# Zero matmuls between the first terms of the projection, and two pieces of work at later row tiles

## The chip, the cores and the metric

The kernel runs on all 8 NeuronCores of one Trainium2 chip, one image of the batch on each, with no traffic between them. The metric is the device time of one launch in microseconds (us), that of the slowest core. The clock that matters here is TensorE's, which the profile shows as a granted share: 1.00 is 2.4 GHz, 0.50 is 1.2 GHz.

## What is computed

Two attention layers follow each other on an input of 8 x 512 x 32 x 32 (batch, channels, height, width), in float32. Cut to what matters (both layers have this form; they differ in their weights):

```
xn  = group_norm(x, 32 groups) * w + b
q, k, v = einsum('oc,bchw->bohw', wq | wk | wv, xn) + bias     # 8 heads of 64 channels, 1024 positions
p   = softmax((q^T k) / sqrt(64))                              # 1024 x 1024 for each head
a   = p @ v
x   = x + einsum('oc,bchw->bohw', wp, a) + bp
```

## The kernel before

Each engine runs a program of its own, written out by hand in one block each; semaphores (`s_...`) tie them together. TensorE has no float32 product at full rate, so most operands are held as a high part and a low part, and a product is the sum of three "terms" (high x high, low x high, high x low). Channels are in 4 blocks of 128 (`ct`), positions in 8 row tiles of 128 for each head.

**The start of the first layer.** While the input arrives by DMA, TensorE multiplies zeros: `warm_up(times)` (L876) issues that many 128x128 by 128x512 bf16 matmuls from the zeroed tile `v_third` into bank 3 of `ps_s`, which nobody reads. VectorE takes the statistics of channel block 0 and then 1 (`bn_stats`, `bn_aggr`, into `bn_mv`, L611 and L624). For each block `group_mean` (L861) and `group_spread` (L869) are matmuls with one column that average over a group; between them VectorE works out `g_dev` and `g_spread` (L630, L636). GpSimd, ScalarE and VectorE then form the high and low part of the normalised input `xn` and of the weights `wqk` and `wvp`.

The first projections are not done tile by tile but term by term as operands appear. `project_parts(ct, tiles, terms)` (L919) issues one matmul (L939) for each tile and term named; tile 0 goes to the bank `ps_qk`, tile 1 to `ps_t`, tiles 2 to 5 to the four banks of `ps_s`. Each first waits for the part of `xn` that it reads (`s_xhigh`, `s_xlow`) and for the part of the weight (`s_whigh`, `s_wlow`). The order of these calls is a list written by hand (L1066 on). In the first layer it begins with all three terms of tile 0, then `group_spread` of block 1, then the first term of tile 1, all terms of tile 2, and so on. After the list `project_v` (L914) makes the rest of V with 48 matmuls.

**The attention.** A loop over g = 0 to 63 takes one row tile of one head in each step; the same loop stands in every engine's program. In step g TensorE does `transpose(g-3)` (6 transposes, L980, into `ps_t`), `scores(g)` (4 matmuls, L963, into two banks of `ps_s`), then a piece of the next head's Q and K projection, or, near the end of a layer, a piece of the output projection (`project_out`, L1059), then every fourth step `probs_v_low` (L999 to L1010) and two steps later `probs_v_high` (L1020), which end in `ps_pv`. Which step has which piece of the output projection is the table `OUT_PIECE_AT` at the top: step: (output tile j, channel block ct), 3 matmuls each. Tile 0 gets three pieces, which are summed in `ps_qk`; the bank is then added to the residual in `xin` by VectorE in step `PARTIAL_AT` (L811), and only after that does the first piece of tile 1, in step 61, take the bank (it waits for `s_joined`).

In step g VectorE does, in this order: `out_sum` (L775, in the step after a `probs_v_high`: it joins two halves of `ps_pv`, one of which ScalarE has copied to `head_half`, L549), `probs_low(g-3)` (two subtractions, L756, that clear the two halves of `ps_t`), `row_inverse(g-1)` (L750, waits for ScalarE's exponential, L527), `row_max(g)` (L744, waits for `scores(g)`), and last, in step `PARTIAL_AT`, the sum into `xin`. `transpose(g)` may write `ps_t` only when `probs_low(g-1)` has read it: TensorE waits for `s_plow` (L975).

```
L65  OUT_PIECE_AT = {55: (0, 0), 57: (0, 1), 58: (0, 2), 61: (1, 0), 62: (1, 1), 63: (1, 2)}
L66  PARTIAL_AT = 59
```

With `PV_HIGH_AT`, steps 54, 58 and 62 have a `probs_v_high`; with `PV_LOW_AT`, steps 56 and 60 have a `probs_v_low`. So step 58 holds a piece of the output projection and, behind it, a `probs_v_high`, and step 59 holds only transposes and scores.

Of the kernel before, what the change touches and what calls it, by code (L numbers as in the profile page):

```python
# [63 lines left out]
OUT_TILES = ((0, 0), (1, 0), (2, 0), (0, 1), (1, 1), (2, 1), (3, 0), (3, 1))  # L64
OUT_DONE = [max(j for j, (o, _) in enumerate(OUT_TILES) if o == ct) + 1 for ct in range(CT)]  # L65

OUT_PIECE_AT = {55: (0, 0), 57: (0, 1), 58: (0, 2), 61: (1, 0), 62: (1, 1), 63: (1, 2)}
PARTIAL_AT = 59
TERMS = ((0, 0), (0, 1), (1, 0))
KD = 2  # L70
KP = QT - KD
# [12 lines left out]
def attention_blocks(nc, x, weights, small, consts, out):  # L84
    ctx = ExitStack()
    with ctx:
# [165 lines left out]
        def units_done(n, i):  # L252

            return UNITS * n + AHEAD + i + 1
# [347 lines left out]
        def _(dve):  # L602
# [66 lines left out]
            def weight_low(n, i):  # L669

                dve.wait_ge(s_whigh, units_done(n, i))
                if i == 0:

                    dve.wait_ge(s_wlow, units_done(n - 1, UNITS - 1))
                raw_i, high, low = raw[:, i % RAW, :], unit_parts(i)[:, 0, :].bitcast(F32), unit_parts(i)[:, 1, :]
                if USES[i][0] == "qk":

                    nc.vector.scalar_tensor_tensor(q_or_k(low, 0), q_or_k(raw_i, 0), SCALE, q_or_k(high, 0), ALU.mult,
                                                   ALU.subtract)
                    nc.vector.tensor_tensor(q_or_k(low, 1), q_or_k(raw_i, 1), q_or_k(high, 1), ALU.subtract).then_inc(s_wlow, 1)  # L680
                else:
                    nc.vector.tensor_tensor(low, raw_i, high, ALU.subtract).then_inc(s_wlow, 1)
# [40 lines left out]
            for n in range(N):  # L723
# [70 lines left out]
                for g in range(G + LAG):  # L794
# [11 lines left out]
                    if g in SPLIT_AT and (n < N - 1 or SPLIT_AT[g] < FIRST_NEXT):  # L806
                        weight_low(n, SPLIT_AT[g])
                    if g == PARTIAL_AT:

# [48 lines left out]
        def _(pe):  # L858
# [10 lines left out]
            def group_spread(m, ct):  # L869

                pe.wait_ge(s_spread, CT * m + ct + 1)
                nc.tensor.matmul(gn_bank(ct)[:, 1:2], gmat, g_spread[:, ct:ct + 1], start=True,
                                 stop=True).then_inc(s_gspread, 1)

            def warm_up(times):

                for _ in range(times):
                    nc.tensor.matmul(ps_s[:, 3, :], v_third[:, 4, :, :].rearrange("p t c -> p (t c)"),
                                     v_third[:, 0:4, :, :].rearrange("p h t c -> p (h t c)"), start=True, stop=True)
# [5 lines left out]
            group_mean(0, 0)  # L885
            warm_up(3)
            group_spread(0, 0)
            warm_up(10)
            group_mean(0, 1)

            for n in range(N):
# [26 lines left out]
                def project_parts(ct, tiles, terms=(0, 1, 2)):  # L918


                    for tile in tiles:
                        order = ((0, 0), (1, 0), (0, 1)) if tile < 2 else TERMS
                        for j in terms:
                            w, v = order[j]
                            weight = units_done(n - 1, FIRST_NEXT if tile < 2 else FIRST_V + ct)

                            pe.wait_ge(s_xlow if v else s_xhigh, parts_done(n, ct, tile if tile < 2 else 0))
                            pe.wait_ge(s_wlow if w else s_whigh, weight)
                            if tile < 2:
                                bank, left = qk_bank(tile), wqk[:, 0, w, P * ct:P * ct + P]  # L930
                                right = xn[:, v, ct, HALF * tile:HALF * tile + HALF]
                            else:
                                bank, left = v_bank(tile - 2), xn[:, v, ct, P * (tile - 2):P * (tile - 2) + P]
                                right = wvp[:, ct, w, :]
                            if ct == 0 and j == 0 and n:

                                pe.wait_ge(*((s_plow, 2 * G * n) if tile == 1 else
                                             (s_y, NP * (n - 1) + (2, None, 3, 6, 7, 8)[tile])))
                            last = nc.tensor.matmul(bank, left, right, start=ct == 0 and j == 0,  # L939
                                                    stop=ct == CT - 1 and j == 2)  # L940
                            if ct == CT - 1 and j == 2:
                                last.then_inc(s_qk if tile < 2 else s_v, 1)
# [123 lines left out]


                if n == 0:
                    project_parts(0, (0,))
                    group_spread(n, 1)  # L1070
                    project_parts(0, (1,), (0,))
                    project_parts(0, (2,))
                    project_parts(0, (3,), (0,))
                    project_parts(0, (1,), (2,))
                    project_parts(0, (3,), (1,))
                    project_parts(0, (4, 5), (0,))
                    project_parts(0, (5,), (1,))
                    group_mean(n, 2)
                    project_parts(0, (3,), (2,))
                    project_parts(0, (4,), (1,))  # L1080
                    project_parts(0, (5,), (2,))
                    project_parts(1, (0,), (0, 1))
                    project_parts(1, (2,), (0,))
                    group_spread(n, 2)
                    project_parts(0, (1,), (1,))
                    project_parts(0, (4,), (2,))
                    project_parts(1, (1,), (0, 1))
                    project_parts(1, (2,), (2,))
                    project_parts(1, (0,), (2,))
                    project_parts(1, (2,), (1,))  # L1090
                    group_mean(n, 3)
                    project_parts(1, (3, 4))
                    project_parts(1, (5,), (1, 2))
                    project_parts(2, (0,), (0,))
                    group_spread(n, 3)
                    project_parts(1, (1,), (2,))
                    project_parts(1, (5,), (0,))
                    project_parts(2, (0,), (1, 2))
                    project_parts(2, (1,))
                    project_parts(2, (2, 3, 4, 5), (0, 1))  # L1100
                    project_parts(3, (0,), (0, 1))
                    project_parts(2, (2, 3, 4, 5), (2,))
                    project_parts(3, (0,), (2,))
                    project_parts(3, (1,), (0, 1))
                    project_parts(3, (2,), (0, 1))
                    project_parts(3, (3, 4), (0,))
                    project_parts(3, (2,), (2,))
                    project_parts(3, (3,), (1, 2))
                    project_parts(3, (1,), (2,))
                    project_parts(3, (4,), (1, 2))  # L1110
                    project_parts(3, (5,))
                else:
                    project_parts(0, (0, 2), (0,))
                    project_parts(0, (0,), (2,))
                    project_parts(0, (1,))
                    project_parts(0, (2,), (2,))
                    project_parts(0, (3, 4), (0,))
                    project_parts(0, (3,), (1,))
                    group_mean(n, 2)
                    project_parts(1, (0,), (1,))  # L1120
                    project_parts(1, (3, 4), (0,))
                    group_spread(n, 2)
                    project_parts(0, (0, 2), (1,))
                    project_parts(0, (3,), (2,))
                    project_parts(1, (0,), (0, 2))
                    project_parts(1, (1,), (0, 1))
                    project_parts(1, (2,))
                    project_parts(0, (4,), (1, 2))
                    group_mean(n, 3)
                    project_parts(1, (3,), (1, 2))  # L1130
                    project_parts(1, (1,), (2,))
                    project_parts(1, (4,), (1, 2))
                    group_spread(n, 3)
                    project_parts(2, (0, 2))
                    project_parts(0, (5,))
                    project_parts(2, (4,))
                    project_parts(1, (5,))
                    project_parts(2, (1,))
                    project_parts(3, (0,), (0, 1))
                    project_parts(2, (5,))  # L1140
                    project_parts(3, (0,), (2,))
                    project_parts(2, (3,))
                    project_parts(3, (2, 1, 3, 4, 5))
# [4 lines left out]
                for g in range(G + LAG):  # L1148
# [6 lines left out]
                    if qk_piece(g):  # L1155
                        project_qk(*qk_piece(g))
                    if g in OUT_PIECE_AT:
                        j, ct = OUT_PIECE_AT[g]
                        project_out(j, PIECE * ct, PIECE * ct + PIECE)
# [74 lines left out]
```

## Time and profile before

| | us |
|---|---|
| median of 3 runs | 516.34 |
| lowest and highest of them | 515.42 and 583.21 |
| the profiled execution's own time | 517.34 |
| its span, first to last instruction, on core 5, the slowest | 515.0 |
| spans of the 8 cores | 510.9 to 515.0 |

| engine (core 5) | busy us | share of the span |
|---|---|---|
| TensorE (PE) matmuls | 501.3 | 97% |
| VectorE (DVE) | 405.1 | 79% |
| ScalarE (ACT) | 366.8 | 71% |
| GpSimd (POOL) | 361.4 | 70% |

The profile covers one execution and one core at a time; 517.34 - 515.0 = 2.34 us of the time lie outside the span. In a timeline a row begins with the start and the duration in us, then the engine, the line of the kernel, the operation, out<-in, the shape and how many instructions are merged (x). In brackets stands how long the engine was idle before it, and whose work ended the wait. Matmuls overlap, and their ends are modelled: a matmul can start a little before the modelled end of the one ahead.

### The profile page before, as it was taken

To read this page: it belongs to the slowest core of one execution; us is meant where nothing else is said; L and a number is where in the kernel's file an instruction comes from. 1 tells how busy PE (TensorE), PEld (TensorE's weight loads), DVE (VectorE), ACT (ScalarE), POOL (GpSimd) and SP (SyncE) were. 2 spreads that over 40 slices of the span, in tenths; PEclk is the share of its full clock that TensorE was granted. 3 is DMA by queue.
4 is the path that set the end of the run, shared out by engine and by line. 5 is a ranking of instruction groups with operands and counts; after the bars stand their busy time and mean duration, and the time that the engine had idled before them with its cause. 6 is when DMAs were issued, how large, how long until landed. Compare 5 with 4: busy or idle time off the path is not lost.

```text
span 515.0 us, 8676 instructions; the slowest of 8 cores (510.9 to 515.0 us)
## 1 busy us (share of the span) xinstructions
PE 501.3 (97%) x2689; PEld 380.9 (74%) x2689; DVE 405.1 (79%) x743; ACT 366.8 (71%) x705; POOL 361.4 (70%) x456
## 2 busy tenths in 40 slices
PE   7999899999999999999999999999999999999997
PEld 3688677777777777767777876777777777776775
DVE  3764889898999898985596378989898989988733
ACT  2364868888888888876244577888888888887730
POOL 1560878888888888888164167888879888888830
PEclk9799999999999999999999999999999999999999
DMA  7225565657576565622020546555575655552204
GB/s 225 93 60 127 102 131 113 134 114 135 133 139 138 128 130 124 133 42 49 4 62 21 123 112 124 112 124 104 128 135 133 135 105 122 113 112 45 42 20 163
DMA packets 91291, 55.25 MB, mean 107 GB/s; under 512 B 73072, under 2 KB 73200, under 8 KB 91248
## 3 DMA queue, kind: packets, MB, share of 16 engines
q1 hardware_dynamic: 90816, 54.29, 48.2%
q10 hardware_dynamic: 432, 0.42, 0.3%
q8 instruction: 22, 0.36, 0.3%
q14 instruction: 21, 0.17, 0.1%
HBM read 10.65 MB, written 2.10 MB: 25 GB/s over the span
## 4 chain that ended last, share of the span: by engine, by line
PE 85%; DVE 8%; ACT 2%; issue 1%; DMA 1%; POOL 1%; SPq 0%; POOLq 0%; ACTq 0%
PE ps_s L963 20%; PE ps_t L980 15%; PE ps_qk L903 13%; PE ps_pv L1020 9%; PE ps_s L1059 5%; PE ps_pv L999 5%; PE ps_s L914 4%; PE ps_s L939 4%; PE ps_pv L1010 3%; PE ps_pv L1005 3%; DVE neg_max L744 3%; PE ps_qk L1059 2%; DMA xin<-x 1%; ACT probs L527 1%; PE ps_t L939 1%
## 5 line engine op out<-in xcount | busy, mean ns | idle before, releaser
L389 POOL TENSOR_SCALAR probs<-probs,row_inv 128x1024 f32<-128x1024 f32 x128 | 143.8, 1123 | 62.9 <-DVE row_inv L750 56.6
L744 DVE TENSOR_REDUCE neg_max<-ps_s 128x1 f32<-128x1024 f32 x128 | 154.1, 1204 | 0.0
L527 ACT ACTIVATE probs<-ps_s,neg_max 128x1024 f32<-128x1024 f32 x128 | 143.4, 1120 | 10.1 <-DVE neg_max L744 7.3
L963 PE MATMUL ps_s<-k_lh,q_parts 128*128 128x512 f32 x512 | 149.0, 412 | 0.6 <-ACT probs L527 0.5
L756 DVE TENSOR_TENSOR probs_t_low<-ps_t,probs_t 128x384 f16<-128x384 f32 x256 | 129.5, 546 | 4.0 <-ACT probs_t L538 3.6
L538 ACT ACTIVATE probs_t<-ps_t 128x384 fp32r<-128x384 f32 x256 | 111.6, 489 | 25.8 <-PE ps_t L980 24.7
L980 PEld LDWEIGHTS ps_t<-cst,probs 128*128 128x128 f32 x768 | 90.1, 140 | 28.0 <-issue 6.0
L980 PE MATMUL ps_t<-cst,probs 128*128 128x128 f32 x768 | 106.0, 274 | 4.5 <-DVE probs_t_low L756 3.8
L963 PEld LDWEIGHTS ps_s<-k_lh,q_parts 128*128 128x128 f32 x512 | 86.9, 189 | 12.5 <-ACT probs L527 1.3
L404 POOL TENSOR_TENSOR pair<-probs,pair 128x256 f16<-128x256 f32 x128 | 87.0, 680 | 10.7
L903 PE MATMUL ps_qk<-xn,wqk 128*128 128x512 f32 x336 | 86.1, 391 | 0.0
L903 PEld LDWEIGHTS ps_qk<-xn,wqk 128*128 128x128 f32 x336 | 63.1, 188 | 14.4
L401 POOL TENSOR_SCALAR pair<-probs 128x256 f16<-128x256 f32 x128 | 54.4, 425 | 14.2 <-DMA pair_t<-pair 3.3
L423 POOL TENSOR_TENSOR va<-head_out,va 64x512 fp32r<-64x512 f32 x32 | 41.0, 1281 | 19.5 <-ACT va L558 17.3
L750 DVE RECIPROCAL row_inv<-row_sum 128x1 f32<-128x1 f32 x128 | 20.8, 162 | 40.3 <-ACT probs L527 40.0
L1020 PE MATMUL ps_pv<-probs_t,va 128*128 128x512 f32 x192 | 50.0, 395 | 0.0
L549 ACT ACTIVATE head_half<-ps_pv,par 64x512 f32<-64x512 f32 x32 | 21.9, 685 | 29.4 <-PE ps_pv L1020 29.4
L1020 PEld LDWEIGHTS ps_pv<-probs_t,va 128*128 128x128 f32 x192 | 36.1, 188 | 8.5
L1059 PE MATMUL ps_s<-va,wvp 128*128 128x512 f32 x150 | 37.8, 398 | 0.5 <-DVE xin L782 0.5
L775 DVE SCALAR_TENSOR_TENSOR head_out<-ps_pv,head_half 64x512 f32<-64x512 f32 x32 | 21.7, 680 | 19.7 <-ACT head_half L549 11.5
L493 ACT ACTIVATE qk_part<-ps_qk,qk_shift 128x512 fp32r<-128x512 f32 x30 | 20.7, 688 | 19.9 <-PE ps_qk L903 16.6
L1059 PEld LDWEIGHTS ps_s<-va,wvp 128*128 128x128 f32 x150 | 27.3, 188 | 6.9 <-DVE xin L782 1.3
(75 smaller groups left out, 515.9 us busy)
## 6 DMA issues: line engine op xcount, KB each, us to landing
k_lh<-qk_part SPq DMA_DIRECT2D x64, 128.0 KB, 2.3
q_parts<-qk_part SPq DMA_DIRECT2D x32, 256.0 KB, 3.1
q_parts<-qk_part SPq DMA_DIRECT2D x64, 128.0 KB, 3.2
raw<-weights SPq DMA_DIRECT2D x31, 256.0 KB, 3.3
pair_t<-pair SPq DMA_TRANSPOSE x128, 2.5
out<-xin SPq DMA_DIRECT2D x8, 256.0 KB, 2.3
xin<-x SPq DMA_DIRECT2D x3, 512.0 KB, 10.6
xin<-x SPq DMA_DIRECT2D x2, 256.0 KB, 6.8
```

The lines of the kernel that those rows point to most:

```text
L389: nc.gpsimd.tensor_scalar(probs[:, s, :], probs[:, s, :], row_inv[:, g % 4:g % 4 + 1], PROB_SCALE, ALU.mult, ALU.mult).then_inc(s_norm, 1)
L401: nc.gpsimd.tensor_scalar(pair[:, s, 0, :], probs[:, s, 0:CD], 1.0, 1.0, ALU.mult, ALU.mult).then_inc(s_pone, 1)
L404: nc.gpsimd.tensor_tensor(pair[:, s, 1, :], probs[:, s, 0:CD], pair[:, s, 0, :], ALU.subtract).then_inc(s_ptwo, 1)
L527: nc.scalar.activation(probs[:, g % LAG, :].rearrange("p (b n) -> p b n", b=2), ps_s[:, b:b + 2, :], ACT.Exp, bias=neg_max[:, g % 4:g % 4 ...
L538: nc.scalar.activation(probs_t[:, g // 4 % 2, KB * b:KB * b + KB, q:q + P], ps_t[:, b, 0:P * KB].rearrange("p (k q) -> p k q", k=KB), ACT. ...
L744: nc.vector.reduce_max(neg_max[:, g % 4:g % 4 + 1], ps_s[:, b:b + 2, :], AX.XY, negate=True).then_inc(s_max, 1)
L756: nc.vector.tensor_tensor(probs_t_low[:, g // 4 % 2, KB * b:KB * b + KB, q:q + P], ps_t[:, b, 0:P * KB].rearrange("p (k q) -> p k q", k=KB ...
L903: last = nc.tensor.matmul(ps_qk[:, :], wqk[:, h % 2, w, P * (j % CT):P * (j % CT) + P], xn[:, v, j % CT, HALF * k:HALF * k + HALF], start= ...
L963: last = nc.tensor.matmul(ps_s[:, b + k, :], q_parts[:, w, s, P * qt:P * qt + P], k_lh[:, s, HALF * k:HALF * k + HALF], start=w == 0, stop ...
L980: last = nc.tensor.transpose(ps_t[:, b, P * k:P * k + P], probs[:, g % LAG, P * c:P * c + P], ident)
L1020: last = nc.tensor.matmul(ps_pv[:, :], v_view[:, h, kt, :], probs_t[:, k % 2, kt, :], start=False, stop=kt == KP - 1)
L1059: mm = nc.tensor.matmul(bank, wvp[:, o, w, P * ct:P * ct + P], a_view[:, ct, v, HALF * k:HALF * k + HALF], start=i in firsts, stop=i in lasts)
```

## The change

Two things are altered, both in the order of work; nothing that is computed changes. First, on the first layer's start, the block of zero matmuls behind `group_spread(0, 0)` grows from 10 to 14, and four pairs of zero matmuls are put between projection terms: behind the first, the second and the third term of tile 0 and behind the first term of tile 1. Second, in both layers the third piece of output tile 0 is issued in step 59 in place of 58, and the sum of its bank into `xin` follows in step 60 in place of 59.

```
-OUT_PIECE_AT = {55: (0, 0), 57: (0, 1), 58: (0, 2), 61: (1, 0), 62: (1, 1), 63: (1, 2)}
-PARTIAL_AT = 59
+OUT_PIECE_AT = {55: (0, 0), 57: (0, 1), 59: (0, 2), 61: (1, 0), 62: (1, 1), 63: (1, 2)}
+PARTIAL_AT = 60
...
             group_mean(0, 0)
             warm_up(3)
             group_spread(0, 0)
-            warm_up(10)
+            warm_up(14)
             group_mean(0, 1)
...
                 if n == 0:
-                    project_parts(0, (0,))
+                    project_parts(0, (0,), (0,))
+                    warm_up(2)
+                    project_parts(0, (0,), (1,))
+                    warm_up(2)
+                    project_parts(0, (0,), (2,))
+                    warm_up(2)
                     group_spread(n, 1)
                     project_parts(0, (1,), (0,))
+                    warm_up(2)
                     project_parts(0, (2,))
```

TensorE at the start of the first layer, from `group_mean` of block 1 (L867) on; L878 are the zero matmuls, L939 with `ps_qk` the three terms of tile 0, L872 is `group_spread` of block 1:

```order
 L867 MATMUL ps_t<-bn_mv,cst 128x1
-L939 MATMUL ps_qk<-xn,wqk 128x512 x3
+L939 MATMUL ps_qk<-xn,wqk 128x512
+L878 MATMUL ps_s<-v_third 128x512 x2
+L939 MATMUL ps_qk<-xn,wqk 128x512
+L878 MATMUL ps_s<-v_third 128x512 x2
+L939 MATMUL ps_qk<-xn,wqk 128x512
+L878 MATMUL ps_s<-v_third 128x512 x2
 L872 MATMUL ps_t<-g_spread,cst 128x1
 L939 MATMUL ps_t<-xn,wqk 128x512
+L878 MATMUL ps_s<-v_third 128x512 x2
 L939 MATMUL ps_s<-wvp,xn 128x512 x4
```

Six zero matmuls now stand ahead of `group_spread` of block 1, and two ahead of the four matmuls of tiles 2 and 3.

TensorE from step 58 (the first two rows) to the transposes and scores of step 60 (the last two rows), the same in both layers; L1059 is the piece of the output projection, L1020 `probs_v_high`:

```order
 L980 MATMUL ps_t<-cst,probs 128x128 x6
 L963 MATMUL ps_s<-k_lh,q_parts 128x512 x4
-L1059 MATMUL ps_qk<-va,wvp 128x512 x3
-L1020 MATMUL ps_pv<-probs_t,va 128x512 x6
-L980 MATMUL ps_t<-cst,probs 128x128 x6
-L963 MATMUL ps_s<-k_lh,q_parts 128x512 x4
+L1020 MATMUL ps_pv<-probs_t,va 128x512 x6
+L980 MATMUL ps_t<-cst,probs 128x128 x6
+L963 MATMUL ps_s<-k_lh,q_parts 128x512 x4
+L1059 MATMUL ps_qk<-va,wvp 128x512 x3
 L980 MATMUL ps_t<-cst,probs 128x128 x6
 L963 MATMUL ps_s<-k_lh,q_parts 128x512 x4
```

The three matmuls are now behind the scores of step 59, directly ahead of the transposes of step 60.

VectorE from the inverse and the maximum of step 59 (the first two rows) on; L811 is the sum into `xin`, L756 `probs_low`:

```order
 L750 RECIPROCAL row_inv<-row_sum 128x1
 L744 TENSOR_REDUCE neg_max<-ps_s 128x1
+L756 TENSOR_TENSOR probs_t_low<-ps_t,probs_t 128x3x128 x2
+L750 RECIPROCAL row_inv<-row_sum 128x1
+L744 TENSOR_REDUCE neg_max<-ps_s 128x1
 L811 TENSOR_TENSOR xin<-ps_qk,xin 128x512
-L756 TENSOR_TENSOR probs_t_low<-ps_t,probs_t 128x3x128 x2
-L750 RECIPROCAL row_inv<-row_sum 128x1
-L744 TENSOR_REDUCE neg_max<-ps_s 128x1
 L756 TENSOR_TENSOR probs_t_low<-ps_t,probs_t 128x3x128 x2
 L750 RECIPROCAL row_inv<-row_sum 128x1
```

The sum now stands ahead of `probs_low` of step 61, no longer ahead of that of step 60.

## Rows read from the trace of the kernel before

**Rows 1.** The page, part 4: the chain that ended last, by engine

```profile
PE 85%; DVE 8%; ACT 2%; issue 1%; DMA 1%; POOL 1%; SPq 0%; POOLq 0%; ACTq 0%
```

**Rows 2.** Spans of the cores and their mean granted TensorE clock

```profile
core 1: 512.7 us, clock 1.000
core 2: 511.0 us, clock 0.997
core 5: 515.0 us, clock 0.992
```

**Rows 3.** Stretches, core 1: length, PE busy (instructions), granted clock, DMA share, GB/s

```profile
16.00:19.00 3.00, 2.82 (x14) 1.00 0.37 95
```

**Rows 4.** Such stretches on core 5

```profile
10.00:13.00 3.00, 2.64 (x14) 1.00 1.06 340
13.00:16.00 3.00, 1.85 (x6) 0.90 0.59 208
16.00:19.00 3.00, 3.00 (x9) 0.50 0.26 91
19.00:22.00 3.00, 3.00 (x10) 0.50 0.21 70
```

**Rows 5.** Timeline of TensorE, core 1, start of the first layer

```profile
9.32 0.81 PE L878 MATMUL ps_s<-v_third 128*128 128x512 bf16 x3
...
10.20 2.32 PE L878 MATMUL ps_s<-v_third 128*128 128x512 bf16 x10
13.19 0.38 PE L867 MATMUL ps_t<-bn_mv,cst 128*128 128x1 f32 x2 [0.66 <-DVE bn_mv L624]
13.43 0.48 PE L939 MATMUL ps_qk<-xn,wqk 128*128 128x512 f32 x1
14.07 1.01 PE L939 MATMUL ps_qk<-xn,wqk 128*128 128x512 f32 x2 [0.15 <-DVE wqk L680]
15.72 0.38 PE L872 MATMUL ps_t<-g_spread,cst 128*128 128x1 f32 x2 [0.64 <-DVE g_spread L636]
...
16.28 1.09 PE L939 MATMUL ps_s<-wvp,xn 128*128 128x512 f32 x4
17.55 0.50 PE L939 MATMUL ps_t<-xn,wqk 128*128 128x512 f32 x1 [0.18 <-DVE xn L666]
```

**Rows 6.** Timeline of TensorE, core 5, start of the first layer

```profile
15.84 0.59 PE L872 MATMUL ps_t<-g_spread,cst 128*128 128x1 f32 x2 [0.64 <-DVE g_spread L636]
...
16.86 1.91 PE L939 MATMUL ps_s<-wvp,xn 128*128 128x512 f32 x4
```

**Rows 7.** Timeline of TensorE, core 5, steps 58 to 61, and step 60 of layer 2

```profile
220.82 0.96 PE L1059 MATMUL ps_qk<-va,wvp 128*128 128x512 f32 x3
221.61 1.55 PE L1020 MATMUL ps_pv<-probs_t,va 128*128 128x512 f32 x6
...
223.57 1.17 PE L963 MATMUL ps_s<-k_lh,q_parts 128*128 128x512 f32 x4
225.21 0.92 PE L980 MATMUL ps_t<-cst,probs 128*128 128x128 f32 x6 [0.47 <-DVE probs_t_low L756]
...
230.48 0.86 PE L1059 MATMUL ps_qk<-va,wvp 128*128 128x512 f32 x3
...
472.78 0.92 PE L980 MATMUL ps_t<-cst,probs 128*128 128x128 f32 x6 [0.47 <-DVE probs_t_low L756]
```

**Rows 8.** Timeline of VectorE, core 5, steps 58 to 61

```profile
222.14 1.21 DVE L744 TENSOR_REDUCE neg_max<-ps_s 128x1 f32<-128x1024 f32 x1
223.92 0.68 DVE L775 SCALAR_TENSOR_TENSOR head_out<-ps_pv,head_half 64x512 f32<-64x512 f32 x1 [0.57 <-ACT head_half L549]
...
227.25 0.68 DVE L811 TENSOR_TENSOR xin<-ps_qk,xin 128x512 f32<-128x512 f32 x1
...
228.84 1.21 DVE L744 TENSOR_REDUCE neg_max<-ps_s 128x1 f32<-128x1024 f32 x1
229.96 1.01 DVE L756 TENSOR_TENSOR probs_t_low<-ps_t,probs_t 128x384 f16<-128x384 f32 x2
```

## The prediction

> **What bounds the kernel now.** I read the chain that ended last first: 85% of it is TensorE [rows 1], so a change counts only by what it does to TensorE's path. Then the spans of the cores, because the slowest core is the metric: core 5 is at 515.0 us with a mean clock of 0.992, core 1 at 512.7 with 1.000, and core 2 shows a small loss too (0.997) [rows 2]. Then the granted clock in stretches of 3 us over the start, core by core. The reader is to see that core 5 has 1.00 up to 13 us, then 0.90, and 0.50 from 16 to 22 us [rows 4], while core 1 has 1.00 in the same stretch with 14 instructions where core 5 has 9 [rows 3]. 0.50 is the 1.2 GHz level, 1.00 the 2.4 GHz level. The durations agree: the same four matmuls take 1.91 us on core 5 and 1.09 on core 1 [rows 5, 6].
>
> What it costs: core 5 ends 515.0 - 512.7 = 2.3 us behind core 1 [rows 2], and only 0.12 of that is a later start (`group_spread` of block 1 at 15.84 against 15.72 [rows 5, 6]); the other 2.2 are the slow stretch. What TensorE did before the fall: it had stood idle three times, for 0.66, 0.15 and 0.64 us on core 1, each ended by VectorE [rows 5], and the last is the same 0.64 on core 5 [rows 6]. The mean of 0.90 over 13 to 16 us is 0.6 us at 0.50, so the clock fell at about 15.4, inside that last idle time.
>
> Last the timelines around step 59. There TensorE runs out of work: the transposes of step 60 start at 225.21 after an idle 0.47, released by `probs_low`, and the same row stands in the second layer at 472.78 [rows 7]. The scores ahead of it start at 223.57. Four such matmuls hand over to the next instruction after about 1.01 us (their 1.17 less an overlap of 0.17, the overlap read from 220.82 + 0.96 against a next start of 221.61 [rows 7]), so TensorE was free at 224.57 and lost 0.64. VectorE was late because it stood idle itself for 0.57 us for `head_half`, ScalarE's copy of what `probs_v_high` produced [rows 8].
>
> **The four more zero matmuls (10 to 14).** One costs (2.32 - 0.81) / 7 = 0.216 us, from 3 against 10 of them [rows 5]. Fourteen take 2.32 + 4 x 0.216 = 3.18 us and hand over 0.17 before that: 10.20 + 3.01 = 13.21, against 13.19 where `group_mean` started anyway [rows 5]. Cost 0.02. The cover is the wait for VectorE's `bn_mv`; without it they cost 0.86.
>
> **The pairs between the terms.** Two cost 0.43. A term costs (1.09 - 0.17) / 4 = 0.23 [rows 5]. Term one ends its slot at 13.45 + 0.23 = 13.68, the pair at 14.11; term two started at 14.07, so it is 0.04 late. It ends at 14.34, the pair at 14.77, term three at 15.00, the pair behind it at 15.43. `group_spread` waits for VectorE until 15.72 [rows 5]; all of this is hidden, for VectorE reads no bank of `ps_qk` here and its `g_dev` needs only `group_mean`. The fourth pair stands behind the first term of tile 1: the four matmuls go from 16.28 to 16.71 and hand over at 16.71 + 0.92 = 17.63, and their successor, which waits for `xn`, started at 17.55 [rows 5]. Cost 0.08. So the twelve zero matmuls cost 0.08 us on a core whose clock holds; exposed in full they are 12 x 0.216 = 2.6. I take 0.08, since each wait that covers them has its row. Queued behind the last pair is the whole program of TensorE, so what is not hidden there moves everything.
>
> **What they give.** On core 5's schedule they fill the idle 0.66 and 0.15 and leave some 0.3 of the 0.64. If the clock then holds, the slowest core is core 1's kind: 515.0 - 2.3 = 512.7. No row shows the clock with these gaps filled, so the bounds are 0 (it falls all the same) and -2.3; I take -2.3, because the fall on core 5 lies inside the gap that is filled most, and everything up to it has the same times on core 1.
>
> Here a rule of the Trainium skill bears on it. The rows show cores 1 and 5 with the same gaps within 0.02 us and only one with a fall. "TensorE: Matmul & The Clock Gate", section "What's actually happening", says that the throttled clock is the default, that activity releases it, and that the hardware's check runs free of the kernel's start. By that rule which core falls is a matter of where its check lies, a fall stays possible on some core, and the sum is 514.2 or 517.3 (below) by the draw; by the rows alone it is 514.2.
>
> **The moved piece.** In step 58 `probs_v_high` follows the scores directly, so it starts at 220.82 in place of 221.61 [rows 7], 0.79 earlier, and so does the copy to `head_half`. VectorE's `out_sum` then no longer waits for that, but for its own maximum, which ends at 222.14 + 1.21 = 223.35: it goes from 223.92 to 223.35, 0.57 earlier [rows 8]. `probs_low` behind it follows, so the transposes of step 60 are released at 225.21 - 0.57 = 224.64. TensorE's own work up to there is the same in sum and ends at 224.57, so it is VectorE that is late next, by 0.07. Gain 0.57 a layer.
>
> **The moved sum.** It was at 227.25 and pushed `probs_low` of step 60; now it stands behind the maximum of step 60. That maximum started at 228.84 [rows 8]; with the shift of 0.57, and 0.1 more since the sum no longer pushes it, it starts at 228.17 and hands over after 1.12 (229.96 - 228.84), at 229.29. The sum then takes 0.68 to 229.97, and the first piece of output tile 1, which waits for it, wants to start at 230.48 - 0.57 = 229.91 [rows 7, 8]. With the semaphore it is 0.1 late. `probs_low` of step 61 is 0.5 later than it was against TensorE, which takes up its slack. I give back 0.12 a layer. Bounds: the hole of 0.64 wholly closed and nothing given back, -0.64; or the sum's full 0.68 on the path, -0.57 + 0.68 = +0.11. I take -0.45, so -0.9 for two layers (-1.3 to +0.2).
>
> **Sum**, against the profiled execution: 517.34 - 2.3 (clock) + 0.08 (zero matmuls) - 0.9 (steps 58 to 61) = 514.2 us. Its 517.34 is 1.0 above the median of 516.34 and 1.9 above the lowest run of 515.42. I read the latter as a run in which no late core fell: core 1's span with the 2.34 around it gives 515.04. Against the median the forecast is -0.4%, far below the 2% that a measurement of this kernel can tell from no change.
>
> **Rivals.** First: the clock falls on the slowest core all the same. For it: two of eight cores lost clock (means under 0.998 [rows 2]), and core 5 had no more idle time than core 1. Against: the gaps shrink by more than half. Then the pair behind tile 1 runs at double duration, 2 x 0.43 = 0.86, with nothing to hide it, and the time is 517.34 + 0.86 - 0.9 = 517.3.
>
> Second: the move in steps 58 to 61 gives nothing, because the wait for `probs_low` is replaced by the one for the sum. For it: the first piece of tile 1 has under 0.1 us of room. Against: the wait removed is on the chain and the new one is short. Time 517.34 - 2.3 + 0.08 = 515.1.
>
> Third, on the other side: the clock falls earlier, around 13.4 us, and all of the eight zero matmuls in between run at the half level. For it: zeros may count for little as work, and they are still zeros where they now stand. Against: core 5 had 1.00 until 13 us with the ten zero matmuls ahead [rows 4]. From 13.43 to 16.28 core 1 has 4 projection matmuls; with 8 zero ones at 0.43 each the 12 take 5.1 us in place of 2.85, 2.3 more, so 517.34 + 2.3 - 0.9 = 518.7, slower than before by 0.5% against the median. It decides from the point where the granted clock is below 1.00 before the second term.
>
> Fourth: the zero matmuls are exposed in part and do hold the clock, as where VectorE's chain is faster than I read; half of them on the path give 514.2 + 1.3 = 515.5.
>
> **How the numbers follow.** Forecast 0.55; the fall all the same 0.18; no gain in the row tiles 0.13; exposed zero matmuls 0.08; earlier fall 0.04; and 0.02 for a start that the arrival of the input makes shorter or longer by 1 us. All cases lie within 2% of 516.34, that is within 506.0 to 526.7: faster 0.01, same 0.97, slower 0.02. The range leaves out the earlier fall and takes in the fall all the same in most of its spread: 512.9 (all bounds at their good end, 517.34 - 2.3 - 1.3 = 513.7, with 0.8 less for an earlier input) to 517.0.
>
> **What would show it.** In the profile after: granted clock 1.00 on all cores from 10 to 25 us; `group_spread` of block 1 still released by VectorE with some 0.3 us of idle ahead; no idle time ahead of the first term of tile 1 or `group_mean` of block 1; the idle 0.47 ahead of step 60's transposes down to about 0.07 in both layers; the row L775 with no wait for `head_half`; a short idle time ahead of the L1059 row in step 61. A slowest core with a clock under 0.995, or a wait of over 0.3 us in step 61, would make it wrong.

## The result and the profile after

The changed kernel takes 513.76 us (median of 5 runs, 513.09 to 513.95), the kernel before beside it 517.18 (median of 5). The medians here and below take in a few runs of a second, slower state (two of these five, at 583 us), while every ratio is of the fast runs alone; the three fast ones of the kernel before have a median of 516.34. The ratio is 0.9954, 95% interval 0.9940 to 0.9968: 0.46% less, clear of the noise but within the 2% that was named. The forecast was 514.2 in a range of 512.9 to 517.0. The profiled execution took 513.72 us with a span of 511.7, again on core 5.

The spans of the cores, with their mean granted clock; the rows that answer to [rows 2]:

```profile
core 1: 509.1 us, clock 1.000
core 2: 509.7 us, clock 1.000
core 5: 511.7 us, clock 1.000
```

Stretches of the start on core 5 (length, TensorE busy and instructions, granted clock, DMA share, GB/s):

```profile
10.00:13.00 3.00, 3.00 (x17) 1.00 0.96 314
13.00:16.00 3.00, 2.98 (x15) 1.00 0.57 138
16.00:19.00 3.00, 3.00 (x16) 1.00 0.20 68
```

Against [rows 4] the clock is 1.00 throughout (2.4 GHz), and TensorE stands idle for 0.02 us of 9, where it had 1.85 busy of 3 in the second stretch alone.

TensorE's timeline there, core 5, answers to [rows 5] and [rows 6]:

```profile
9.20 3.18 PE L878 MATMUL ps_s<-v_third 128*128 128x512 bf16 x14
12.22 0.35 PE L867 MATMUL ps_t<-bn_mv,cst 128*128 128x1 f32 x2
12.43 0.47 PE L939 MATMUL ps_qk<-xn,wqk 128*128 128x512 f32 x1
12.74 0.60 PE L878 MATMUL ps_s<-v_third 128*128 128x512 bf16 x2
13.06 0.52 PE L939 MATMUL ps_qk<-xn,wqk 128*128 128x512 f32 x1
...
14.10 0.60 PE L878 MATMUL ps_s<-v_third 128*128 128x512 bf16 x2
14.72 0.38 PE L872 MATMUL ps_t<-g_spread,cst 128*128 128x1 f32 x2
...
15.54 1.28 PE L939 MATMUL ps_s<-wvp,xn 128*128 128x512 f32 x4
```

The waits in brackets are gone, the one for `bn_mv` and the one ahead of `group_spread`: the last pair has its modelled end at 14.70 and `group_spread` starts at 14.72. Some 0.3 us of idle time had been forecast there. It is still VectorE that sets this start: from the first `group_spread` to this one it takes 5.76 us on this core, as on core 5 before. The other cores look the same but for core 3, whose `group_mean` of block 1 still waits 0.23 us for `bn_mv`.

Steps 58 to 61 on TensorE, core 5, answer to [rows 7]:

```profile
216.80 1.17 PE L963 MATMUL ps_s<-k_lh,q_parts 128*128 128x512 f32 x4
217.81 1.54 PE L1020 MATMUL ps_pv<-probs_t,va 128*128 128x512 f32 x6
...
220.76 0.84 PE L1059 MATMUL ps_qk<-va,wvp 128*128 128x512 f32 x3
221.59 0.92 PE L980 MATMUL ps_t<-cst,probs 128*128 128x128 f32 x6
222.35 1.15 PE L963 MATMUL ps_s<-k_lh,q_parts 128*128 128x512 f32 x4
...
225.65 1.17 PE L963 MATMUL ps_s<-k_lh,q_parts 128*128 128x512 f32 x4
226.80 0.96 PE L1059 MATMUL ps_qk<-va,wvp 128*128 128x512 f32 x3
227.59 0.82 PE L980 MATMUL ps_t<-cst,probs 128*128 128x128 f32 x6
```

The idle 0.47 ahead of the transposes is gone. A new wait shows as a distance: from the scores of step 61 to the first piece of tile 1 it is 226.80 - 225.65 = 1.15 us in place of 1.01.

VectorE in the same steps, core 5, answers to [rows 8]:

```profile
219.19 1.21 DVE L744 TENSOR_REDUCE neg_max<-ps_s 128x1 f32<-128x1024 f32 x1
220.31 0.67 DVE L775 SCALAR_TENSOR_TENSOR head_out<-ps_pv,head_half 64x512 f32<-64x512 f32 x1
...
224.94 1.21 DVE L744 TENSOR_REDUCE neg_max<-ps_s 128x1 f32<-128x1024 f32 x1
226.06 0.68 DVE L811 TENSOR_TENSOR xin<-ps_qk,xin 128x512 f32<-128x512 f32 x1
```

`out_sum` follows the maximum after 1.12 us with no wait for `head_half`; the sum is now in step 60.

**Where the time went, by stage.** Four landmarks cut the span: the first `group_spread`, the first scores of each layer, and the second layer's first `group_mean`. On core 7 of the changed kernel they are:

```profile
9.26 0.38 PE L872 MATMUL ps_pv<-g_spread,cst 128*128 128x1 f32 x2
...
43.59 1.07 PE L963 MATMUL ps_s<-k_lh,q_parts 128*128 128x512 f32 x4
...
255.79 0.28 PE L867 MATMUL ps_pv<-bn_mv,cst 128*128 128x1 f32 x2
...
290.33 1.07 PE L963 MATMUL ps_s<-k_lh,q_parts 128*128 128x512 f32 x4
```

The same differences for other cores, in us; the last stage is the span less the last landmark:

| | first `group_spread` at | start of layer 1 | attention 1 | start of layer 2 | attention 2 and end |
|---|---|---|---|---|---|
| before, core 4 | 8.90 | 34.37 | 212.99 | 34.54 | 220.50 |
| before, core 5 | 10.08 | 36.86 | 212.99 | 34.57 | 220.50 |
| after, core 7 | 9.26 | 34.33 | 212.20 | 34.54 | 219.87 |
| after, core 5 | 8.96 | 34.42 | 213.05 | 34.53 | 220.74 |

Against core 4 before, core 7 after is 0.79 and 0.63 us shorter in the attention stages, and the same elsewhere; in a second profile of the changed kernel (f1) most cores have 212.39 to 212.41 and 219.86 to 219.95, which is 0.6 us a layer. On core 5 the start of layer 1 gives 2.44 us, and the input came 1.12 earlier, which is luck. Its attention stages gained nothing, for some 1.5 us came in that are not in the steps of the change. 0.78 and 0.34 of them come where GpSimd waits for a DMA, found on some cores in kernels with and without the move (last section); 0.47 lie behind the last matmul, from which it takes 3.70 us to the end of the span, against 3.23 to 3.26 on six of the eight cores. 2.34 us around the span became 2.02.

### The profile page after: what moved, and what is told of

It reads as the page before. It is cut to its first block, busy times and chain, and to the rows that moved or that the text cites. A ratio compares the mean times of both kernels' runs of the same rounds, so it can differ in the third digit from the quotient of the medians.

```text
span 511.7 us, 8700 instructions; the slowest of 8 cores (509.1 to 511.7 us)
## 1 busy us (share of the span) xinstructions
PE 501.2 (98%) x2701; PEld 379.4 (74%) x2701; DVE 405.6 (79%) x743; ACT 367.2 (72%) x705; POOL 361.5 (71%) x456
## 4 chain that ended last, share of the span: by engine, by line
PE 79%; DVE 7%; ACT 4%; POOL 4%; DMA 2%; issue 2%; SPq 1%; POOLq 0%; ACTq 0%
PE ps_s L963 18%; PE ps_t L980 14%; PE ps_qk L903 11%; PE ps_pv L1020 8%; PE ps_s L1059 5%; PE ps_s L914 4%; PE ps_pv L999 4%; PE ps_s L939 4%; PE ps_pv L1010 3%; DVE neg_max L744 3%; PE ps_s L878 2%; PE ps_pv L1005 2%; DMA pair_t<-pair 2%; ACT probs L527 2%; PE ps_qk L1059 2%
## 5 line engine op out<-in xcount | busy, mean ns | idle before, releaser
L756 DVE TENSOR_TENSOR probs_t_low<-ps_t,probs_t 128x384 f16<-128x384 f32 x256 | 129.7, 547 | 4.2 <-ACT probs_t L538 3.5
L1020 PE MATMUL ps_pv<-probs_t,va 128*128 128x512 f32 x192 | 50.0, 395 | 0.0
L1020 PEld LDWEIGHTS ps_pv<-probs_t,va 128*128 128x128 f32 x192 | 36.1, 188 | 8.5
L1059 PE MATMUL ps_s<-va,wvp 128*128 128x512 f32 x150 | 37.8, 398 | 0.5 <-DVE xin L782 0.5
L1059 PEld LDWEIGHTS ps_s<-va,wvp 128*128 128x128 f32 x150 | 27.3, 188 | 7.0 <-DVE xin L782 1.3
(75 smaller groups left out, 516.4 us busy)
```

The costliest lines, as they stand in the source:

```text
L756: nc.vector.tensor_tensor(probs_t_low[:, g // 4 % 2, KB * b:KB * b + KB, q:q + P], ps_t[:, b, 0:P * KB].rearrange("p (k q) -> p k q", k=KB ...
L1020: last = nc.tensor.matmul(ps_pv[:, :], v_view[:, h, kt, :], probs_t[:, k % 2, kt, :], start=False, stop=kt == KP - 1)
L1059: mm = nc.tensor.matmul(bank, wvp[:, o, w, P * ct:P * ct + P], a_view[:, ct, v, HALF * k:HALF * k + HALF], start=i in firsts, stop=i in lasts)
```

## The experiments

Ratios are to the kernel before on the same chip. "Fell" counts executions of a core with a mean granted clock under 0.9985, a line drawn between the values in the results (they are 0.999 and 1.000, or 0.998 and less). The kernel before beside these runs fell in 190 of 496. In 61 of those 62 executions at least one core fell, and in 52 the slowest core was one of them: that is how a fall with a chance of 38% a core reaches the metric nearly every time.

| kernel | median us | beside it, before | ratio, 95% interval | fell |
|---|---|---|---|---|
| e1 zero matmuls only | 515.11 | 516.43 | 0.9976 (0.9967 to 0.9984) | 2 of 96 |
| e2 piece and sum only | 514.69 | 516.43 | 0.9967 (0.9954 to 0.9980) | 12 of 40 |
| e3 changed, sum in step 59 | 513.86 | 516.43 | 0.9942 (0.9928 to 0.9957) | 2 of 40 |
| e4 sum in step 60 only | 517.18 | 516.43 | 1.0013 (1.0003 to 1.0023) | 26 of 64 |
| e5 fourteen only | 515.36 | 515.71 | 0.9986 (0.9974 to 0.9998) | 33 of 96 |
| e6 pairs only | 514.74 | 515.71 | 0.9979 (0.9967 to 0.9991) | 0 of 88 |
| e7 two in place of ten | 516.80 | 515.71 | 1.0017 (1.0007 to 1.0028) | 88 of 88 |
| e8 changed, groups of four | 515.24 | 515.71 | 0.9991 (0.9975 to 1.0006) | 2 of 80 |
| f1 changed, again | 513.11 | 515.96 | 0.9947 (0.9934 to 0.9961) | 0 of 40 |
| f2 as e3, again | 513.32 | 515.96 | 0.9951 (0.9938 to 0.9963) | 0 of 40 |
| f3 pairs and piece, 10 zeros, sum at 59 | 512.83 | 515.96 | 0.9943 (0.9930 to 0.9955) | 1 of 40 |
| f4 as f3, 24 zeros at first | 513.46 | 515.96 | 0.9958 (0.9945 to 0.9972) | 0 of 40 |

**e1, the zero matmuls alone.** The kernel before with these lines of the change:

```
-            warm_up(10)
+            warm_up(14)
...
-                    project_parts(0, (0,))
+                    project_parts(0, (0,), (0,))
+                    warm_up(2)
+                    project_parts(0, (0,), (1,))
+                    warm_up(2)
+                    project_parts(0, (0,), (2,))
+                    warm_up(2)
                     group_spread(n, 1)
                     project_parts(0, (1,), (0,))
+                    warm_up(2)
```

> Only the zero matmuls (10 to 14, and the four pairs); steps 58 to 60 as before. My theory: the two parts are independent; this one keeps the clock at 1.00 on all cores through the start and costs under 0.1 us, so spans of 510.5 to 513.2 and a time of 514.9 to 515.1, some 1.2 us above the changed kernel. PE's hole of 0.47 us ahead of step 60's transposes stays. Rival (the clock was chance and the gain is the move's): mean clocks of 0.99 on some core in some run, and a time near 516 to 517.

515.11 us, and the hole of 0.47 stays. The clock fell in 2 of 96, against 62 of 160 in the kernel before beside it: the rival that the clock was chance is out. "1.00 on all cores" was a little too much.

**e2, the move alone.**

```
-OUT_PIECE_AT = {..., 58: (0, 2), ...}
-PARTIAL_AT = 59
+OUT_PIECE_AT = {..., 59: (0, 2), ...}
+PARTIAL_AT = 60
```

> Only the piece at step 59 and the sum at step 60, the zero matmuls as before. My theory: 0.62 us less per layer, 1.2 in all, on every core, and clock falls on one or two cores of eight as in the kernel before, so runs spread from 514.2 (no late core falls) to 516.2. Rival (only the clock matters): same as before within 0.3 us.

514.69 us, and in the profile core 4 has 212.39 and 219.83 in the attention stages against 212.99 and 220.50: 0.6 a layer. The clock falls nearly as often as before (12 of 40). So the two parts are independent as far as the intervals tell: 0.9976 x 0.9967 = 0.9943, beside 0.9954 and 0.9947 for both. The median is 1.7 us below that beside it where the stages give 1.2; none of the 12 falls was a deep one, which five runs can owe to luck.

**e3, the sum left in step 59.** The changed kernel with one line back:

```
-PARTIAL_AT = 60
+PARTIAL_AT = 59
```

> The changed kernel with the sum left in step 59. If the sum in step 60 is what gives back 0.14 us ahead of the first piece of tile 1 and 0.1 ahead of the transposes of step 62 in each layer, this is 0.2 to 0.5 us faster than the changed kernel (513.3 to 513.6), and the scores of step 61 hand over to the L1059 row after 1.01 us in place of 1.15. Rival: the sum in step 59 then pushes probs_low of step 60 as before, the transposes of step 61 wait for it, and the time is equal or 0.3 us slower.

TensorE of e3, core 5, steps 58 to 61:

```profile
216.94 1.17 PE L963 MATMUL ps_s<-k_lh,q_parts 128*128 128x512 f32 x4
...
221.74 0.92 PE L980 MATMUL ps_t<-cst,probs 128*128 128x128 f32 x6
...
225.79 1.18 PE L963 MATMUL ps_s<-k_lh,q_parts 128*128 128x512 f32 x4
226.80 0.86 PE L1059 MATMUL ps_qk<-va,wvp 128*128 128x512 f32 x3
```

The distance in step 61 is 1.01 again, and the first attention stage takes 212.14 us on core 0 of e3, against 212.40 on most cores with the piece in step 59 and the sum in step 60 (core 4 of f1, for one). So the sum's new place costs 0.26 us a layer. The time does not show it: 513.86 in this set (513.37 over the five runs in the ratio) and, beside the changed kernel, 513.32 in f2 against 513.11 in f1, where 0.5 less was expected and within 0.1 by the rival.

> The changed kernel once more, as the yardstick of this chip: 2.4 to 3.0 us below the kernel before, at most 1 core execution in 40 with lost clock.

> The changed kernel with the sum in step 59, beside the changed kernel on one chip. The trace showed 12.81 us from the scores of step 58 to probs_v_high of step 62 in place of 13.07, so 0.5 us less for two layers if nothing else ends later. Rival (the wait of tile 1's first piece has a cover I do not see): within 0.1 us of the changed kernel.

The mean span of the 40 core executions is 510.02 in f2 against 510.21 in f1 with a standard error of 0.13 each, so the runs as a whole can neither confirm nor deny 0.5 us. The stages show it: 212.13 us in the first attention stage on two cores of f2, 212.39 in f1. The time leaves it open.

**e4, the sum alone moved.** The kernel before with

```
-PARTIAL_AT = 59
+PARTIAL_AT = 60
```

> The kernel before with only the sum moved to step 60. My theory: it can only cost, 0.1 to 0.3 us in each layer through the later probs_low of step 61 and the wait of tile 1's first piece; time 516.5 to 517.8, with the hole of 0.47 us unchanged. Rival (the sum's place made the hole, as it stands ahead of probs_low of step 60): the hole shrinks and the time falls by 0.3 us or more.

517.18 us, ratio 1.0013; attention 1 goes from 212.99 to 213.26 (core 4), 0.27 more, and the hole of 0.47 is unchanged. The rival that the sum's place made the hole is out. With e3 this splits the move: the piece gives 212.99 - 212.14 = 0.85 a layer, the sum takes 0.26 back.

**e5 and e6, which of the zero matmuls hold the clock.** e6 is e1 with the 10 left as it was; e5 is the kernel before with only

```
-            warm_up(10)
+            warm_up(14)
```

> The kernel before with 14 zero matmuls in place of 10 and no pairs: the idle 0.66 us ahead of group_mean of block 1 is filled, the 0.15 and 0.64 stay. So far 100 of 264 core executions without the added zeros lost clock (mean under 0.9985), 4 of 176 with them. If each gap counts, the share falls between the two, to 10 to 25%, and the time to 515.3 to 516.2. Rival (only the last gap matters, inside which core 5 fell): the share stays near 38%, the time at 516.2 to 516.6. Other rival (the first gap alone matters): the share is 2% and the time 515.1.

> The kernel before with the four pairs and 10 zero matmuls as before: the idle 0.66 us stays, the 0.15 goes and the 0.64 shrinks to 0.24. If the last gap decides, 2 to 5% of the core executions lose clock and the time is 515.1. If each gap counts, 10 to 25% and 515.3 to 516.0. If only the first counts, 38% and 516.4.

The pairs alone: 0 of 88. The fourteen alone: 33 of 96, near the 38% of the kernel before. So the gaps that the pairs fill, the 0.15 and the 0.64 together, decide whether the clock falls, and the first does not; no run fills the 0.64 alone. Yet e5 was slightly faster than before (0.9986) where that reading said "no gain". Its 33 falls all have a mean of 0.997, while the kernel before beside it had 13 of its 101 falls at 0.993 or less, by which four would be expected here. So filling the first gap seems to make the falls shorter, not rarer; neither expectation had that. The time is weak evidence for it, as some 0.25 us of its gain lie outside the span (last section). The times expected in this set rest on 516.4 for the kernel before; beside these runs it had 515.71. Core 1 of e5 shows the remaining kind, right behind the last gap. Its mean clock is 0.64 from 16 to 19 us, which is 2.2 us at 0.50, so it fell at 16.8, 0.9 us after the gap had ended:

```profile
15.93 0.38 PE L872 MATMUL ps_t<-g_spread,cst 128*128 128x1 f32 x2 [0.64 <-DVE g_spread L636]
16.18 0.48 PE L939 MATMUL ps_t<-xn,wqk 128*128 128x512 f32 x1
16.50 1.60 PE L939 MATMUL ps_s<-wvp,xn 128*128 128x512 f32 x4
```

Four matmuls take 1.60 us in place of 1.09.

**e7, a longer gap.** The kernel before with

```
-            warm_up(10)
+            warm_up(2)
```

> The kernel before with 2 zero matmuls in place of 10 ahead of group_mean of block 1: idle time there 0.66 + 8 x 0.216 = 2.4 us. If idle time at the start is what lets the clock fall, well over half of the core executions lose clock, the slowest core nearly always, and the time is 517.0 to 518.5. Rival (zero matmuls do nothing for the clock): share 38% and 516.4, as before.

88 of 88. Stretches of core 1 of e7:

```profile
10.00:13.00 3.00, 0.91 (x6) 1.00 1.01 327
13.00:16.00 3.00, 2.35 (x6) 0.50 0.54 201
16.00:19.00 3.00, 3.00 (x9) 0.50 0.40 100
```

Zero matmuls do hold the clock: without eight of them it falls on every core. The time, 516.80, is 0.2 below the range expected, which was built on 516.4 for the kernel before; against the 515.71 beside it, e7 is 1.1 us slower where 0.6 to 2.1 was expected.

**e8, twice the pairs.** The changed kernel with, in all four places behind the projection terms,

```
-                    warm_up(2)
+                    warm_up(4)
```

> The changed kernel with four groups of 4 zero matmuls in place of the pairs. By my working the cover ends inside the second pair's room: term two 0.43 us later than with pairs, term three 0.87, group_spread of block 1 at some 1.0 us behind VectorE's release, and the last group 0.43 more. All of it is on TensorE's path: 1.2 to 1.5 us slower than the changed kernel, 514.9 to 515.3, with no clock lost. Rival (zero matmuls are hidden whatever their number): 513.8.

TensorE of e8, core 1; the waits behind it are gone and the work is late:

```profile
15.84 0.28 PE L872 MATMUL ps_t<-g_spread,cst 128*128 128x1 f32 x2
15.98 0.48 PE L939 MATMUL ps_t<-xn,wqk 128*128 128x512 f32 x1
16.30 1.04 PE L878 MATMUL ps_s<-v_third 128*128 128x512 bf16 x4
16.99 1.28 PE L939 MATMUL ps_s<-wvp,xn 128*128 128x512 f32 x4
```

From its first `group_spread` (8.95) to the second block's it takes 15.84 - 8.95 = 6.89, against 14.72 - 8.96 = 5.76 on core 5 after: 1.13 more where some 1.0 was expected, and the start of layer 1 is 35.8 to 35.9 us in place of 34.4 on seven cores, 1.45 more. So the cover ends within some 0.1 us of where the sum of [rows 5] put it. The time was 515.24, in the range expected, but the kernel before had 515.71 here: by the ratios e8 is 1.9 to 2.3 us slower than the changed kernel, with an uncertainty of about 1, and has no gain left that can be told from none. "No clock lost" missed, with 2 of 80.

**f3 and f4, two further versions.** f3 is the changed kernel with two of its edits taken back, f4 is f3 with more zero matmuls ahead of everything:

```
-PARTIAL_AT = 60
+PARTIAL_AT = 59
...
-            warm_up(14)
+            warm_up(10)
...
-            warm_up(20)
+            warm_up(24)     (f4 alone)
```

> The pairs, the piece at 59 and the sum in step 59, with 10 zero matmuls as before in place of 14. Pairs alone lost no clock in 88 core executions, so the four extra should do nothing here: equal to the kernel with 14 within 0.15 us. Rival (the extra four guard some runs): 1 to 3 core executions of 40 with lost clock, and 0.2 us more.

> As the last, with 24 zero matmuls in place of 20 ahead of the first group_mean. The falls left with the pairs came behind an idle 2.4 us there on a core whose input came late. Theory: these go, and cores with early input start up to 0.6 us later, which the slowest core hides: time equal or 0.1 us less. Rival (the cores with early input are as often the slowest at the end as the others): 0.2 to 0.6 us slower.

f3 has the lowest median of all, 512.83 us. Against the changed kernel on the same chip (513.11) the intervals overlap, so it is as good, not shown to be better; its stages, 212.15 and 219.65 on core 4, are 0.25 each below those of f1 (212.40, 219.88). f4 is slower: mean span 510.61 against 509.91, standard error 0.12 each. Its rival holds: the earliest first `group_spread` in its profile is at 8.77 us, where f3 has 8.29 and f1 7.72. The reason for f4 was a fall seen in e3 on core 3, behind a late input:

```profile
9.85 0.35 PE L867 MATMUL ps_pv<-bn_mv,cst 128*128 128x1 f32 x2 [2.42 <-DVE bn_mv L624]
...
10.95 4.87 PE L878 MATMUL ps_s<-v_third 128*128 128x512 bf16 x14
15.66 0.28 PE L867 MATMUL ps_t<-bn_mv,cst 128*128 128x1 f32 x2
```

Here the fourteen zero matmuls run partly at 1.2 GHz, take 4.87 us in place of 3.18, and are then the thing that `group_mean` waits for. This is the third rival's mechanism one step earlier: the zero matmuls themselves run at the half level and stand on the path. It costs 1.3 us here (35.72 for the start of layer 1). Core 7 of e8 shows the same, with an idle 2.16 ahead and again 4.87 us for the fourteen.

## Why the prediction was right, point by point

- **What bounds the kernel.** Right: the slowest core's clock and the hole in step 60 were the two places, and e1 and e2 show that each pays by itself.
- **Cost of the zero matmuls, 0.08 us.** Slightly less: the start of layer 1 is 34.33 to 34.43 on seven cores after (34.65 on core 3, where block 1's statistics came late), 34.35 to 34.40 on those of before with no fall, so it is 0 to 0.05. The room ahead of `group_spread` was 0.1 smaller than counted: terms and pairs take 12.43 to 14.70, less the overlap of 0.17, 2.10 us where the sum had 1.98. e8 bears that out.
- **What they give, -2.3 us.** Right for the profiled execution: 36.86 became 34.42. As a statement about the median it was too much. A mean of 0.993 or less, as on core 5 (0.992), is rare (8 of 160 core executions beside e1); most falls are at 0.997, where the start of layer 1 is 35.4 to 35.7, about 1.1 us longer. e1 gives 1.3 us on the median, not 2.3, and 0.1 of that lies outside the span. That the median of before was 1.0 below the profiled time was the sign of it.
- **Which gap.** The prediction put the fall inside the last of three gaps. That holds for core 5, but not for the common fall. The stretch and the end of the last gap on core 2 of before:

```profile
13.00:16.00 3.00, 2.55 (x9) 0.70 0.68 199
```

```profile
13.45 0.38 PE L872 MATMUL ps_t<-g_spread,cst 128*128 128x1 f32 x2 [0.64 <-ACT wvp L468]
```

Its mean of 0.70 is 1.8 us at 0.50, so the clock fell at 14.2, 0.75 us after the last gap had ended at 13.45, while TensorE was busy. In the profiles of before, e2, e4 and e5, eleven cores lost clock around this gap: two inside it (core 5 of before and of e4), and these two are the deep falls, of 2.5 us; the other nine 0.06 to 1.0 us behind it, at about 1.1 us each. So the idle time makes the fall possible, but the fall need not lie in it, and where it lies goes with its size. e6 against e5 (0 of 88, 33 of 96) shows that the last two gaps together decide. By that the four more zero matmuls of the first block were given too much: they seem to shorten falls and matter little with the pairs there. Which core falls differs from run to run: the 190 falls lie on all eight cores, 21 to 25 on each. This agrees with the free-running check that "TensorE: Matmul & The Clock Gate" of the Trainium skill describes in "What's actually happening".
- **The moved piece, -0.57 a layer.** Mis-sized: 0.85. The prediction let VectorE start `out_sum` at the modelled end of its maximum (1.21 us), but the hand-over comes after 1.12; and it left the stretch from the transposes to the scores of step 60 as it was. That was 226.16 - 225.21 = 0.95 and is 0.73 to 0.76 now. In both kernels the first of these scores starts 0.15 us behind the end of ScalarE's exponential of step 58 (with its accumulator read), for which `scores(60)` waits, and on ScalarE that exponential stands behind the copy to `head_half`. Before, core 5, TensorE and ScalarE:

```profile
219.75 1.17 PE L963 MATMUL ps_s<-k_lh,q_parts 128*128 128x512 f32 x4
...
224.81 1.12 ACT L527 ACTIVATE probs<-ps_s,neg_max 128x1024 f32<-128x1024 f32 x1
225.82 0.19 ACT L527 ACTIVATION_READ_ACCUMULATOR probs<-ps_s,neg_max 128x1 f32 x1
...
226.16 1.17 PE L963 MATMUL ps_s<-k_lh,q_parts 128*128 128x512 f32 x4
```

After, core 5:

```profile
220.99 1.12 ACT L527 ACTIVATE probs<-ps_s,neg_max 128x1024 f32<-128x1024 f32 x1
222.01 0.19 ACT L527 ACTIVATION_READ_ACCUMULATOR probs<-ps_s,neg_max 128x1 f32 x1
```

Counted from the scores of step 58 (219.75 before, 216.80 after) the exponential came at 224.81 - 219.75 = 5.06 us and comes at 220.99 - 216.80 = 4.19, which is 0.87 earlier, the size of the 0.85. The 0.57 forecast, 0.09 for the hand-over and 0.2 for the scores make 0.86. The prediction had followed the copy to VectorE and not to ScalarE itself, and its bound of -0.64 for a hole wholly closed was passed by the piece alone, because the scores' wait behind the hole was taken as fixed.
- **The moved sum, +0.12.** Mis-sized as well: 0.26, of which the distance in step 61 is 0.14, and 0.1 more stands ahead of the transposes behind it (226.80 to 227.59 in the timeline, 0.79 in place of 0.70). The mechanism was the one named. Both errors together make -0.59 where -0.45 was forecast, so the sum was closer than its terms.
- **The rivals.** The fall all the same, on the slowest core: 2 of 96 (e1), 0 of 80 for the changed kernel in both sets. The stated range ended at 517.0, so that this rival, priced at 517.3, lay just outside it. No gain in the row tiles: out by e2. Exposed zero matmuls: out at this number, true at twice the number. The earlier fall: seen twice, in e3 and e8.
- **The total.** 514.2 against 513.76 and 513.72. Forecast for the profiled execution was -3.1, measured -3.6. The terms on core 5 are: input earlier -1.12, clock -2.44, attention stages +0.06 and +0.24 (the move's -1.2 and 1.5 of other delays), start of layer 2 -0.04, outside the span -0.32. So the near hit in time owes something to an early input and a disturbed pair of stages that cancel.

## What to carry to other kernels

Idle gaps that look harmless because another engine's chain sets the pace can still cost a multiple of themselves if TensorE's clock falls in one: look at the granted clock core by core, and over many runs, since one profile may show the rare deep case. The fall may start up to 1 us behind the gap, when the engine is busy again. Padding is free up to the wait that covers it and costs in full from there, so it is placed gap by gap, by the hand-over times of both engines. When a piece of work is moved off the path to a release, follow every engine that the release feeds; and split a move into its halves, since one of them may be paying for the other.

## What was not expected

**A wait on a transposing DMA comes and goes.** On core 5 of the changed kernel GpSimd waited for `pair_t`:

```profile
118.86 0.40 POOL L401 TENSOR_SCALAR pair<-probs 128x256 f16<-128x256 f32 x1 [1.72 <-DMA pair_t<-pair]
```

and TensorE, some steps on, for GpSimd:

```profile
122.66 0.88 PE L980 MATMUL ps_t<-cst,probs 128*128 128x128 f32 x6 [0.54 <-POOL probs L389]
```

The place is 75 us behind the first scores, and every core of the changed kernel waits there, for 0.81 to 2.03 us. The round from one `probs_v_high` to the next takes 12.17 us with a wait of up to 0.93, 12.26 with 1.03, 12.80 with 1.58, 12.95 with 1.72 and 13.23 with 2.03. So about 0.95 us of the wait is covered, and the rest is paid in full. A core's waits of TensorE for GpSimd in the attention stages sum to 0.4 to 0.5 us where nothing is disturbed and to 0.6 to 2.0 where it is: on four cores of the changed kernel's profile, on four of e4's, on none of the kernel before's and none of e8's. It does not hang on the change, as it comes here well ahead of step 58, and in kernels without the zero matmuls or without the piece's move; what sets it off was not settled. It is a part of why core 5 is the slowest after, though four cores have a later first `group_spread`.

**Falls have sizes.** The mean clock of a core execution is 0.999 or 1.000, or 0.995 to 0.998, or 0.989 to 0.993; the start of layer 1 then takes some 34.4 us, 35.4 to 35.7, or 35.7 (e7, whose zero matmuls are fewer) to 36.95 (e4, core 5); core 7 of e8, with its longer groups and a fall, has 37.45.

**The time around the span is not constant.** Time less the slowest span is 2.1 to 2.2 us on average in the runs of the kernel before and 1.9 to 2.0 in those of every kernel with other numbers of zero matmuls, e7's fewer ones too; e2 and e4, with the same zero matmuls as before, have 2.3 and 2.2. It gives 0.1 to 0.3 us of the gain and has no explanation here.
